# A decoder layer on one core: scores through a ring of five PSUM banks instead of four fixed ones

## The chip, the cores and the metric

The kernel runs on one core of a Trainium2 chip. The metric is the device time of one launch in microseconds, lower is better. The engines that matter here are TensorE (PE in the profile, its weight loads PEld), VectorE (DVE), ScalarE (ACT), GpSimd (POOL) and SyncE (SP), which issues the DMAs. PSUM, into which TensorE writes its results, has eight banks of 512 float32 per partition; here each holds one 128x512 block.

## The reference

Eight sequences of 512 tokens with 256 channels go through a post-norm decoder layer: self attention with 16 heads of 16 channels and a bias from a relative-position table, attention over a context, and a feed-forward layer in which each token goes to one of eight experts.

```python
qkv = x @ w_qkv.T                       # self attention
scores = einsum('bhqd,bhkd->bhqk', q, k) * scale + compute_bias(N, N, rel_bias_table)
x = layernorm(x + (softmax(scores) @ v) @ w_proj.T + b_proj)
scores = einsum('bqhd,bkhd->bhqk', x, ctx) / sqrt(256)   # cross attention, K = V = ctx
x = layernorm(x + softmax(scores) @ ctx)
e = argmax(x @ centroids.T)             # one expert of eight
x = layernorm(x + gate * ffn_e(x))
```

## The kernel before, in words

All three parts are one program written by hand: each engine has its own list of instructions, in the order of the code, and semaphores join them. The attention part is `attention`, and its lists are `tensor_program`, `scalar_program`, `vector_program`, `gpsimd_program` and `sync_program`.

Self attention is eight bodies (b = 0 to 7), one for each sequence, and cross attention eight more (c = 0 to 7, or n = 8 to 15). A body has 16 steps k, one for each group of four heads (k // 4) and block of 128 keys (k % 4). In a step TensorE makes four score blocks of 128 keys by 512 queries (`scores`, line 511), j = 0 to 3, one for each head. In self attention VectorE then adds the near band of the bias in place (`add_band`, line 874); ScalarE takes the exponential into SBUF (`exps`, line 781). Two steps later TensorE multiplies the four blocks by the values and sums them in another bank (`weigh`, line 523). Heads 0 and 1 of a group use the upper and lower rows of the array, and so do 2 and 3.

Block j of every step has the PSUM bank `sc[j]`. So the score of head j in step k + 1 waits until the exponential of head j in step k has read that bank:

```python
wait(pe, exped, UNITS * n + 4 * k + j - 3)     # line 510
```

The other four banks are `ot`, into which `weigh` sums (in cross attention odd groups take `ms[2]`), and `ms[0]` to `ms[2]` for side work. Side work is what TensorE does after `weigh` in a step. In self attention it is, for the next sequence, the projection to queries and keys (`project_qk`, steps 0 to 3 and 12 to 15) and to values (`project_v`, 8 to 11), and for the sequence before, the output projection (`project_out`, 4 to 7) and two transposes of the normed rows (`turn_x1`, after steps 14 and 1). In cross attention it is, for the sequence before, the transposes of the attention's result (`turn_out`, steps 3 to 6), of the normed rows (`turn_x2`, 9 and 10), the affinities to the experts (12 to 15) and a count (`count_experts`, step 1). ScalarE and VectorE read each of these results out of PSUM: `high_qk` and `low_qk` (lines 786 and 909) split a projection into a high and a low part, `high_x1` and `low_x1` (796 and 914) the turned rows, `keep_v` (791) keeps values, `add_x` (922), `add_x2` (954) and `keep_x2T` (1006) take the others. VectorE's small steps between are `turn_sums` (880), `invert_sums` (884), `divide_sums` (890) and `turn_back` (898), together `normalise`.

SyncE issues DMAs in order. In a self body it stores the low and high parts of the projection, then waits for `low_x1` to store the turned rows of two sequences back (`store_x1_parts`, line 334), and only then issues the eight loads of keys and queries for the second half of the body (`load_pair`, lines 320 and 321), which step 8 needs.

After the attention the feed-forward part runs its expert tiles from about 740 us of the span on. The diff does not touch it.

## Time and profile before

| | |
|---|---|
| median of 3 runs | 993.75 us (993.37 to 994.98) |
| profiled execution, first to last instruction | 990.2 us |
| what the runs have beyond that span | about 3.5 us (993.75 less 990.2) |
| mean granted TensorE clock | 0.957 |
| PE busy | 910.2 us (92%) |
| ACT busy | 751.9 us (76%) |
| DVE busy | 697.2 us (70%) |
| POOL busy | 333.8 us (34%) |

The execution that was profiled has no time of its own beside its span; the runs' median is 3.5 us above that span. First scores start at 32.4 us, the self bodies end at 403.6 us, the last cross step's scores start at 688.2 us. PE's busy share says little: a score matmul that waits for its bank in the middle of a group of four leaves the engine's row busy from the first to the last of them. The length of such a row, against that of a row that met no wait, shows the wait.

### The profile page before, as it was taken

Reading aid. Unit: us, or ns where it says so; the run is one execution under the profiler, and the core shown is the slowest. Engines: PE = TensorE matmul, PEld = TensorE weight load, DVE = VectorE, ACT = ScalarE, POOL = GpSimd, SP = SyncE. Lnnn points to the kernel's source line nnn. Section 1 sums busy time; section 2 is a strip of 40 time slices with the busy share of each in tenths; the row PEclk is TensorE's granted clock in tenths of the full one; section 3 lists DMA queues with packets and bytes.
Section 4 is the critical chain, followed back from the end, with each engine's and each line's share of the span. In section 5 each row is a group of like instructions: output and inputs, shape, how many; then the busy total and the mean of one; then the engine's idle time right before and its main releaser. Section 6 shows DMA issues by size and latency. Waiting matters only on the chain. (4 is left out here: it accounts for less than half of the span.)

```text
span 990.2 us, 17054 instructions
## 1 busy us (share of the span) xinstructions
PE 910.2 (92%) x5535; PEld 506.6 (51%) x5535; DVE 697.2 (70%) x1821; ACT 751.9 (76%) x1417; POOL 333.8 (34%) x349
## 2 busy tenths in 40 slices
PE   5599999999999999999999999999328999999992
PEld 2133444444444433333343334333228999999992
DVE  5277877877887887546666766657706988888883
ACT  1378788887878787899999989998018888888781
POOL 4043222231304021001021222122434667566663
PEclk9599999999999999999999999999559999999997
DMA  8987779987786959789677877960246445364561
GB/s 223 217 215 184 193 177 267 253 203 219 204 203 181 223 165 186 153 140 259 135 137 158 165 139 124 174 146 23 84 135 234 157 152 222 138 229 169 181 234 37
DMA packets 76888, 174.19 MB, mean 176 GB/s; under 512 B 16881, under 2 KB 38055, under 8 KB 66728
## 3 DMA queue, kind: packets, MB, share of 16 engines
q1 hardware_dynamic: 69960, 158.18, 64.7%
q0 software_dynamic: 6496, 14.16, 4.1%
q8 instruction: 49, 0.80, 0.4%
q14 instruction: 63, 0.52, 0.2%
q10 hardware_dynamic: 320, 0.52, 0.1%
HBM read 124.05 MB, written 53.73 MB: 180 GB/s over the span
## 5 line engine op out<-in xcount | busy, mean ns | idle before, releaser
L781 ACT ACTIVATE probs<-sc 128x512 f32<-128x512 f32 x1024 | 530.4, 611 | 110.6 <-DVE sc L874 84.2
L511 PE MATMUL sc<-qst,kst 57*128 57x512 f32 (+1 forms) x1024 | 259.3, 470 | 12.2 <-DMA qst<-s_qk 10.2
L874 DVE TENSOR_TENSOR sc<-sc,strip 128x308 f32<-128x308 f32 (+1 forms) x512 | 192.3, 429 | 98.0 <-PE sc L511 96.5
L523 PE MATMUL ot<-probs,vals 128*32 128x512 f32 x1600 | 214.8, 609 | 0.1
L511 PEld LDWEIGHTS sc<-qst,kst 57*128 57x128 f32 (+1 forms) x1024 | 118.2, 186 | 163.3 <-ACT probs L781 117.8
L1767 ACT ACTIVATE f_h_hi<-f_h_ps,par 128x384 fp32r<-128x384 f32 x104 | 60.6, 583 | 42.0 <-PE f_h_ps L1678 37.8
L1803 DVE TENSOR_TENSOR f_h_lo<-f_h,f_h_hi 128x384 fp32r<-128x384 f32 x104 | 57.9, 556 | 25.3 <-ACT f_h L1768 25.2
L1911 POOL DMA_INDIRECT out<-f_normed,f_put_ids x39 | 56.0, 1435 | 54.0 <-DVE f_normed L1838 45.2
L880 DVE STREAM_TRANSPOSE turned<-ot 128x512 f32<-128x512 f32 x50 | 35.3, 707 | 48.6 <-PE ot L523 44.3
L1898 POOL DMA_INDIRECT home<-s_x,get_ids x45 | 54.1, 1203 | 38.8 <-DMA get_ids<-s_tokens 20.0
L1342 POOL TENSOR_SCALAR veps<-mv_self 128x4 f32<-128x4 f32 x8 | 1.9, 233 | 184.7 <-DVE mv_self L932 184.7
L523 PEld LDWEIGHTS ot<-probs,vals 128*32 128x32 f32 x1600 | 31.6, 108 | 55.8 <-issue 51.9
L1768 ACT ACTIVATE f_h<-f_h_ps,par 128x384 f32<-128x384 f32 x104 | 60.0, 577 | 0.0
L523 PE MATMUL ms<-probs,vals 128*32 128x512 f32 x448 | 59.5, 604 | 0.0
L1696 PE MATMUL f_y_ps<-w_hi,f_h_hi 128*128 128x256 f32 x168 | 47.3, 281 | 1.1 <-DVE f_h_lo L1803 1.1
L1696 PE MATMUL f_y_ps<-w_hi,f_h_lo 128*128 128x256 f32 x168 | 47.3, 281 | 0.0
L1696 PE MATMUL f_y_ps<-split,f_h_hi 128*128 128x256 f32 x168 | 47.2, 281 | 0.0
L1331 POOL COPY vals<-home 128x256 f32<-128x256 f32 x32 | 12.3, 400 | 95.6 <-PE ot L523 49.7
L1678 PE MATMUL f_h_ps<-f_xn_hi,w_hi 128*128 128x384 f32 x112 | 40.0, 357 | 3.7 <-DVE f_xn_lo L1790 2.0
L1696 PE MATMUL f_y_ps<-kst,f_h_lo 128*128 128x256 f32 x144 | 40.5, 281 | 0.0
L1696 PE MATMUL f_y_ps<-qst,f_h_hi 128*128 128x256 f32 x144 | 40.5, 281 | 0.0
L1696 PE MATMUL f_y_ps<-kst,f_h_hi 128*128 128x256 f32 x144 | 40.4, 281 | 0.0
(181 smaller groups left out, 1669.7 us busy)
## 6 DMA issues: line engine op xcount, KB each, us to landing
s_qk<-w_hi SPq DMA_DIRECT2D x32, 512.0 KB, 7.3
strip<-in_w_all SPq DMA_DIRECT2D x16, 1024.0 KB, 8.6
f_raw<-in_w_all SPq DMA_DIRECT2D x14, 1024.0 KB, 6.1
s_x<-x SPq DMA_DIRECT2D x8, 1026.0 KB, 11.8
kst<-s_qk SPq DMA_DIRECT2D x32, 256.0 KB, 6.2
qst<-s_qk SPq DMA_DIRECT2D x32, 256.0 KB, 7.4
s_x_parts<-split SPq DMA_DIRECT2D x16, 512.0 KB, 3.1
kst<-s_ctx_parts SPq DMA_DIRECT2D x32, 256.0 KB, 6.2
```

The costliest lines, as they stand in the source:

```text
L511: nc.tensor.matmul(sc[j][:], kst[at:at + rows, i, P * c:P * c + P], qst[at:at + rows, i, :], start=True, stop=True).then_inc(scored, 1)
L523: last = nc.tensor.matmul(sums_bank(n, g)[32 * j:32 * j + 32, :], vals[:, c, 4 * g + j, :], probs[:, k % KEPT, j, :], start=(c == 0), stop ...
L781: nc.scalar.activation(probs[:, k % KEPT, j, :], sc[j][:], ACT.Exp, scale=scale).then_inc(exped, 1)
L874: nc.vector.tensor_tensor(sc[j][:, lo:hi], sc[j][:, lo:hi], band_backwards(rank_of(4 * g + j), at, hi - lo), ALU.add).then_inc(biased, 1)
L880: nc.vector.transpose(turned[:].rearrange("p q f -> p (q f)"), sums_bank(n, g)[:]).then_inc(ot_read, 1)
L1678: last = nc.tensor.matmul(h_ps[f % H_BANKS][:], w[s][:, 0, F * d + P * f:F * d + P * f + P], x[s][:, d, :], start=(n == 0), stop=(n == len ...
L1696: last = nc.tensor.matmul(y_ps[t][:], x[at][:, some], w[s][:, 1, col], start=(f == 0 and n == 0), stop=(f == FC - 1 and n == 2))
L1767: nc.scalar.activation(h_hi[at][:], h_ps[f % H_BANKS][:], ACT.Relu, bias=bias).then_inc(h_hi_ready, 1)
L1768: nc.scalar.activation(h[at][:], h_ps[f % H_BANKS][:], ACT.Relu, bias=bias).then_inc(h_full, 1)
L1803: nc.vector.tensor_tensor(h_lo[at][:], h[at][:], h_hi[at][:].bitcast(F32), ALU.subtract).then_inc(h_ready, 1)
L1898: nc.gpsimd.indirect_dma_start(out=rows[s][:, t, :], out_offset=None, in_=rows_of, in_offset=bass.IndirectOffsetOnAxis(ap=get_ids[s][:, ST ...
L1911: nc.gpsimd.indirect_dma_start(out=out_rows, out_offset=bass.IndirectOffsetOnAxis(ap=put_ids[:, STEP * t:STEP * t + 1].bitcast(U32), axis= ...
```

## The change

The score blocks and the turned rows of `turn_x1` now take seats in one ring of five banks `sc[0]` to `sc[4]`, in the order in which TensorE makes them. A block waits for whatever sat five seats before: an exponential (`exped`), or for a turned block its `low_x1` (`xt_lo`). `ms` has two banks left. In self attention `project_qk`, `project_v` and `project_out` all alternate between `ms[0]` and `ms[1]`, half by half. In cross attention all side work has `ms[0]`, and `ms[1]` takes the odd groups' sums; so `turn_out` waits for the `add_x2` before it (in the last sequence it alternates with `sc[4]`), and the second `turn_x2` for the first `keep_x2T`. On VectorE `low_x1` moves between the first two and the last two bands of its step, and the first `keep_x2T` moves ahead of a `normalise`.

TensorE, self attention, around the transposes after step 14 of body 1 (`ident`); `sc` are score banks, `ms` side banks. Before:

```order
L607 MATMUL ms2<-ident,x1 128x128 x4
L511 MATMUL sc0<-qst,kst 128x512
L511 MATMUL sc1<-qst,kst 128x512
L511 MATMUL sc2<-qst,kst 128x512
L511 MATMUL sc3<-qst,kst 128x512
```

The same place after the change:

```order
L637 MATMUL sc2<-ident,x1 128x128 x4
L549 MATMUL sc3<-qst,kst 128x512
L549 MATMUL sc4<-qst,kst 128x512
L549 MATMUL sc0<-qst,kst 128x512
L549 MATMUL sc1<-qst,kst 128x512
```

The order of TensorE's instructions is the same; only banks moved, and with them the waits.

VectorE, self attention, steps 2 and 3 of a body (bands `sc<-sc,strip`; `split<-ms` is `low_x1`). Before:

```order
L874 TENSOR_TENSOR sc<-sc,strip 128x308 x2
L884 RECIPROCAL rden<-turned 128x16
L874 TENSOR_TENSOR sc<-sc,strip 128x308 x2
L890 TENSOR_TENSOR normed<-turned,rden 128x16x16
L914 TENSOR_TENSOR split<-ms,split 128x512
L874 TENSOR_TENSOR sc<-sc,strip 128x218 x2
```

After:

```order
L903 TENSOR_TENSOR sc<-sc,strip 128x308 x2
L943 TENSOR_TENSOR split<-sc,split 128x512
L913 RECIPROCAL rden<-turned 128x16
L903 TENSOR_TENSOR sc<-sc,strip 128x308 x2
L919 TENSOR_TENSOR normed<-turned,rden 128x16x16
L903 TENSOR_TENSOR sc<-sc,strip 128x218 x2
```

`low_x1` moved from behind step 2's last band and the division to the middle of its bands; in step 15 it moves likewise.

VectorE, cross attention, steps 8 to 10 of a body (`xb<-ms0` is the first `keep_x2T`, the four rows from the transpose of `ms` to `onrm` a `normalise`). Before:

```order
L990 BN_STATS stats_h<-x2 128x6 x2
L993 BN_AGGR mv_h<-stats_h 128x2 x2
L880 STREAM_TRANSPOSE turned<-ms2 128x512
L884 RECIPROCAL rden<-turned 128x16
L890 TENSOR_TENSOR normed<-turned,rden 128x16x16
L898 STREAM_TRANSPOSE onrm<-normed 128x512
L1006 COPY xb<-ms0 128x512
```

After:

```order
L1019 BN_STATS stats_h<-x2 128x6 x2
L1022 BN_AGGR mv_h<-stats_h 128x2 x2
L1035 COPY xb<-ms0 128x512
L909 STREAM_TRANSPOSE turned<-ms1 128x512
L913 RECIPROCAL rden<-turned 128x16
L919 TENSOR_TENSOR normed<-turned,rden 128x16x16
L927 STREAM_TRANSPOSE onrm<-normed 128x512
```

The copy now stands ahead of the four instructions of `normalise`.

The diff, cut to its core:

```diff
+SEATS = 5
...
-        sc = [ctx.enter_context(nc.psum_tensor(f"sc{i}", [P, N], F32)) for i in range(4)]
+        sc = [ctx.enter_context(nc.psum_tensor(f"sc{i}", [P, N], F32)) for i in range(SEATS)]
         ot = ctx.enter_context(nc.psum_tensor("ot", [P, N], F32))
-        ms = [ctx.enter_context(nc.psum_tensor(f"ms{i}", [P, N], F32)) for i in range(3)]
+        ms = [ctx.enter_context(nc.psum_tensor(f"ms{i}", [P, N], F32)) for i in range(2)]
...
+        def turn_place(b, i):
+            return BLOCKS * (b + 1) + 14 if i == 1 else BLOCKS * (b + 2) + 1 if b < B - 1 else BLOCKS * B + 15
+        turn_places = sorted(turn_place(b, i) for b in range(B) for i in range(2))
+        def turns_before(at):
+            return sum(place < at for place in turn_places)
+        def seat(n, k, j):
+            return 4 * (BLOCKS * n + k) + j + turns_before(BLOCKS * n + k)
+        def turn_seat(b, i):
+            at = turn_place(b, i)
+            return 4 * (at + 1) + turns_before(at)
+        turn_seats = {turn_seat(b, i): 2 * b + 1 - i for b in range(B) for i in range(2)}
+        def bank_of(n, k, j):
+            return sc[seat(n, k, j) % SEATS]
+        def wait_for_seat(pe, number):
+            left = number - SEATS
+            if left in turn_seats:
+                pe.wait_ge(xt_lo, turn_seats[left] + 1)
+            elif left >= 0:
+                pe.wait_ge(exped, left + 1 - sum(other < left for other in turn_seats))
...
         def sums_bank(n, g):
-            return ot if n <= B or g % 2 == 0 else ms[2]
+            return ot if n <= B or g % 2 == 0 else ms[1]
...
         def turned_x1(b, i):
-            return (ms[0] if b == B - 1 and i == 0 else ms[2])[:]
+            return sc[turn_seat(b, i) % SEATS][:]
+        def turned_sums(c, t):
+            return sc[SEATS - 1] if c == B - 1 and t % 2 else ms[0]
...
                 for j in range(4):
                     at, i = spot(4 * g + j)
-                    wait(pe, exped, UNITS * n + 4 * k + j - 3)
-                    nc.tensor.matmul(sc[j][:], kst[at:at + rows, i, P * c:P * c + P], qst[at:at + rows, i, :],
+                    wait_for_seat(pe, seat(n, k, j))
+                    nc.tensor.matmul(bank_of(n, k, j)[:], kst[at:at + rows, i, P * c:P * c + P], qst[at:at + rows, i, :],
                                      start=True, stop=True).then_inc(scored, 1)
...
             def project_qk(b, i, d):
                 if d == 0:
-                    if i == 0:
-                        wait(pe, ld_xT, 16 * min(b, 1))
-                        if b == 2:
-                            pe.wait_ge(w_halved, 1)
-                        wait(pe, qk_lo, 4 * b - 1)
-                    elif i == 1:
-                        wait(pe, qk_lo, 4 * b)
-                    elif i == 2:
-                        pe.wait_ge(qk_lo, 4 * b + 1)
-                        wait(pe, out_read, 2 * (b - 1))
+                    if i < 2:
+                        if i == 0:
+                            wait(pe, ld_xT, 16 * min(b, 1))
+                            if b == 2:
+                                pe.wait_ge(w_halved, 1)
+                        wait(pe, qk_lo, 4 * b - 1 + i)
+                        if b == 1:
+                            pe.wait_ge(v_nat, i + 1)
+                    elif b == 0:
+                        pe.wait_ge(qk_lo, i - 1)
                     else:
-                        pe.wait_ge(qk_lo, 4 * b + 2)
-                        wait(pe, v_nat, 2 * b + 1 if b > 0 else 0)
+                        pe.wait_ge(v_nat, 2 * b + i - 1)
...
             def project_v(b, i, t):
-                if t == 0 and i == 0:
-                    pe.wait_ge(qk_lo, 4 * b + (4 if b == 0 else 2))
-                if t == 0 and i == 1:
-                    wait(pe, out_read, 2 * b - 3)
+                if t == 0:
+                    pe.wait_ge(qk_lo, 4 * b + (3 if b == 0 else 1) + i)
+                    wait(pe, out_read, 2 * (b - 2) + 1 + i)
...
-                    last = nc.tensor.matmul(ms[1 + i][:, C * t:C * t + C], x[:, d, tok:tok + P], w[:, d, 2 * C:3 * C],
+                    last = nc.tensor.matmul(ms[i][:, C * t:C * t + C], x[:, d, tok:tok + P], w[:, d, 2 * C:3 * C],
...
                 if t == 0:
                     pe.wait_ge(on_ready, PAIRS * (b + 1))
-                    wait(pe, xt_lo, 2 * b)
-                if t == 2:
-                    wait(pe, qk_lo, min(4 * (b + 2) + 1, 4 * B))
-                bank = (ms[2], ms[0])[t // 2]
+                if t % 2 == 0:
+                    pe.wait_ge(qk_lo, min(4 * (b + 2) + 1 + t // 2, 4 * B))
+                    wait(pe, out_read, 2 * (b - 1) + 1 + t // 2)
+                bank = ms[t // 2]
...
             def turn_x1(b, i):
                 pe.wait_ge(have_x1, b + 1)
-                if i == 1:
-                    wait(pe, v_nat, min(2 * (b + 2) + 2, 2 * B))
-                    pe.wait_ge(out_read, 2 * b + 1)
-                elif b < B - 1:
-                    pe.wait_ge(xt_lo, 2 * b + 1)
-                else:
-                    pe.wait_ge(out_read, 2 * B)
+                wait_for_seat(pe, turn_seat(b, i))
...
-                wait(pe, added, NC * c + max(t - 1, 0))
+                wait(pe, added, NC * c + (t if c < B - 1 else max(t - 1, 0)))
                 for pair in range(PAIRS):
-                    last = nc.tensor.transpose(ms[t % 2][:, P * pair:P * pair + P], onrm[:, pair, P * t:P * t + P], ident[:])
+                    last = nc.tensor.transpose(turned_sums(c, t)[:, P * pair:P * pair + P], onrm[:, pair, P * t:P * t + P], ident[:])
...
             def turn_x2(c, i):
                 pe.wait_ge(have_x2, c + 1)
-                pe.wait_ge(added, NC * c + 3 + i)
+                wait(pe, x2_read, 2 * c + i)
                 for t in range(NC):
-                    last = nc.tensor.transpose(ms[i][:, P * t:P * t + P], x2[:, t, P * i:P * i + P], ident[:])
+                    last = nc.tensor.transpose(ms[0][:, P * t:P * t + P], x2[:, t, P * i:P * i + P], ident[:])
...
             def end_self_early(b, k):
                 if k == 2:
+                    if b > 0:
+                        low_x1(b - 1, 0)
                     invert_sums(b, G - 1)
+                if k == 15:
+                    low_x1(b, 1)
...
                 if k == 2:
                     divide_sums(b, G - 1)
-                    if b > 0:
-                        low_x1(b - 1, 0)
...
-                if k == 15:
-                    low_x1(b, 1)
-                    if b == B - 1:
-                        low_x1(b, 0)
+                if k == 15 and b == B - 1:
+                    low_x1(b, 0)
...
+                    if k in (10, 11):
+                        keep_x2T(c - 1, k - 10)
                     if k in (7, 10, 14):
                         normalise(n, (7, 10, 14).index(k))
                     if k == 8:
                         norm_x2(c - 1)
                     if k == 9:
                         stats_of_x2(c - 1, range(0, 2))
-                    if k in (10, 11):
-                        keep_x2T(c - 1, k - 10)
```

The parts left out follow with the bank that these functions give; in `weigh`, the wait for `xt_lo` at the first use of `ms` for odd groups' sums is one for `out_read`.

## Rows read from the trace of the kernel before

**Rows 1.** The waits of the whole run: engine, line, releaser: us in total, times, longest.
```profile
PEld sc L511 <- ACT probs L781: 117.8, 301, 1.6
...
ACT probs L781 <- DVE sc L874: 84.2, 109, 10.9
```

**Rows 2.** Stage table; columns: stretch, us, PE, PEld, DVE, ACT, POOL busy, PEclk, DMA, GB/s.
```profile
219.84:266.23 46.39, 46.30 (x266) 20.25 (x265) 37.34 (x99) 37.38 (x73) 12.33 (x13) 1.00 0.79 205
359.04:403.55 44.51, 43.18 (x218) 15.74 (x217) 35.89 (x96) 34.25 (x66) 8.57 (x9) 0.92 0.69 166
512.34:547.85 35.51, 35.51 (x228) 13.71 (x227) 23.73 (x76) 32.68 (x66) 8.75 (x13) 1.00 0.77 149
```

**Rows 3.** Line 511 alone, one stretch for each of the sixteen bodies.
```profile
32.40:81.34 48.94, 17.53 (x65) 7.91 (x66) 0.87 0.90 216
...
219.84:266.23 46.39, 15.48 (x65) 7.04 (x65) 1.00 0.79 205
...
359.04:403.55 44.51, 21.03 (x65) 9.13 (x65) 0.92 0.69 166
...
512.34:547.85 35.51, 15.72 (x65) 7.34 (x65) 1.00 0.77 149
...
sum 658.10, PE 259.33 PEld 118.13; mean PE 16.21 PEld 7.38
```

**Rows 4.** Timeline, self body 4: start us, us, engine, line, what, [idle before <-releaser].
```profile
248.25 1.09 ACT L781 ACTIVATE probs<-sc 128x512 f32<-128x512 f32 x2 [0.34 <-DVE sc L874]
...
248.52 1.36 PE L511 MATMUL sc<-qst,kst 57*128 57x512 f32 x4
...
249.39 0.18 PEld L511 LDWEIGHTS sc<-qst,kst 57*128 57x128 f32 x1 [0.31 <-ACT probs L781]
...
251.73 0.73 PE L511 MATMUL sc<-qst,kst 57*128 57x512 f32 x4
```

**Rows 5.** Timeline, self body 4, around its second load of keys and queries.
```profile
226.04 2.39 POOL L1368 TENSOR_TENSOR ctxT<-ctxT,ctx_hi 128x1024 fp32r<-128x1024 f32 x1
...
227.91 0.81 DVE L890 TENSOR_TENSOR normed<-turned,rden 128x256 f32<-128x256 f32 x1
...
228.64 0.68 DVE L914 TENSOR_TENSOR split<-ms,split 128x512 fp32r<-128x512 f32 x1
...
229.35 0.36 SPq L334 DMA_DIRECT2D s_x_parts<-split  x1
...
229.81 1.71 SPq L320 DMA_DIRECT2D kst<-s_qk  x1
...
239.40 0.41 DVE L890 TENSOR_TENSOR normed<-turned,rden 128x256 f32<-128x256 f32 x1
...
242.92 0.19 PEld L511 LDWEIGHTS sc<-qst,kst 57*128 57x128 f32 x2 [0.42 <-DMA qst<-s_qk]
```

**Rows 6.** Timeline, self body 7.
```profile
366.34 1.54 DVE L890 TENSOR_TENSOR normed<-turned,rden 128x256 f32<-128x256 f32 x1
```

**Rows 7.** Timeline, cross body 11, three steps.
```profile
520.63 0.44 PE L621 MATMUL ms<-ident,onrm 128*128 128x128 f32 x2
...
521.00 0.73 PE L511 MATMUL sc<-qst,kst 48*128 48x512 f32 x4
521.11 0.79 DVE L954 TENSOR_TENSOR xr<-ms,ctxT 128x64 f32<-128x64 f32 x4 [0.35 <-PE ms L621]
521.54 4.09 ACT L781 ACTIVATE probs<-sc 128x512 f32<-128x512 f32 x8 [0.42 <-PE sc L511]
...
522.66 0.44 PE L621 MATMUL ms<-ident,onrm 128*128 128x128 f32 x2
...
523.03 1.12 PE L511 MATMUL sc<-qst,kst 48*128 48x512 f32 x4
```

**Rows 8.** Timeline, cross body 11, steps 9 and 10.
```profile
533.59 0.66 PE L628 MATMUL ms<-ident,x 128*128 128x128 f32 x4
...
535.86 0.65 DVE L1006 COPY xb<-ms 128x512 f32<-128x512 f32 x1
```

More of the change, by code:

```diff
@@ L659, in count_experts @@
                 every = chosen[:].rearrange("p t e -> p (t e)")
-                nc.tensor.matmul(ms[1][:, 0:NC * E], earlier[:], every, start=True, stop=True)
-                nc.tensor.matmul(ms[1][:, NC * E:2 * NC * E], ones[:], every, start=True, stop=True).then_inc(pre_mm, 1)
+                nc.tensor.matmul(ms[0][:, 0:NC * E], earlier[:], every, start=True, stop=True)
+                nc.tensor.matmul(ms[0][:, NC * E:2 * NC * E], ones[:], every, start=True, stop=True).then_inc(pre_mm, 1)
             def end_self(b, k):
@@ L702, in peek @@
                 wait(pe, exped, UNITS * n)
+                wait(pe, xt_lo, turns_before(BLOCKS * n))
                 for pair in range(PAIRS):
@@ L780, in exps @@
                         wait(act, summed, BLOCKS * n + k - KEPT + 1)
-                    nc.scalar.activation(probs[:, k % KEPT, j, :], sc[j][:], ACT.Exp, scale=scale).then_inc(exped, 1)
+                    nc.scalar.activation(probs[:, k % KEPT, j, :], bank_of(n, k, j)[:], ACT.Exp, scale=scale).then_inc(exped, 1)
             def high_qk(b, i):
@@ L790, in keep_v @@
                 wait(act, v_ready, G * b)
-                nc.scalar.activation(vnat[:, 2 * i:2 * i + 2, :].rearrange("p t c -> p (t c)"), ms[1 + i][:], ACT.Copy).then_inc(v_nat, 1)
+                nc.scalar.activation(vnat[:, 2 * i:2 * i + 2, :].rearrange("p t c -> p (t c)"), ms[i][:], ACT.Copy).then_inc(v_nat, 1)
             def high_x1(b, i):
@@ L873, in add_band @@
                     dve.wait_ge(scored, UNITS * b + 4 * k + j + 1)
-                    nc.vector.tensor_tensor(sc[j][:, lo:hi], sc[j][:, lo:hi], band_backwards(rank_of(4 * g + j), at, hi - lo),
+                    bank = bank_of(b, k, j)
+                    nc.vector.tensor_tensor(bank[:, lo:hi], bank[:, lo:hi], band_backwards(rank_of(4 * g + j), at, hi - lo),
                                             ALU.add).then_inc(biased, 1)
@@ L921, in add_x @@
                 two = slice(2 * i, 2 * i + 2)
-                nc.vector.tensor_tensor(xr[:, two, :], (ms[2], ms[0])[i][:].rearrange("p (t c) -> p t c", t=2), xb[:, two, :], ALU.add).then_inc(out_read, 1)
+                nc.vector.tensor_tensor(xr[:, two, :], ms[i][:].rearrange("p (t c) -> p t c", t=2), xb[:, two, :], ALU.add).then_inc(out_read, 1)
             def take_stats(b, i):
```

13 lines of the change are left out of this document (5 added, 8 removed).

## The prediction

> **What bounds the kernel now.** I read the waits of the whole run first, then a stage table, then line 511 by bodies, then single steps. In the waits, the longest one in which TensorE stands is its score weight load behind the exponential, 117.8 us in 301 waits; ScalarE in turn stood 84.2 us behind VectorE's bands [rows 1]. Both are ends of one loop: score, band, exponential, bank free, next score. The stage table says that no engine fills a self body of 46.39 us: DVE and ACT are busy 37.3 us each; PE's 46.30 includes its waits. In a cross body of 35.51 us ACT is busy 32.68 us [rows 2].
>
> How much of PE's busy time is waiting is read from line 511. Four scores that meet no wait make a row of 0.73 us, in self and in cross attention [rows 4, 7]. Sixteen such rows are 11.7 us. Line 511 takes 15.48 us in self body 4, so 3.8 us of that body is waiting between scores; the other steady bodies are alike. It takes 15.72 us in a cross body (4.0 us waiting), 17.53 in body 0 and 21.03 in body 7, and 259.33 in all sixteen [rows 3]. 259.3 less 16 times 11.7 is 72 us. That is the ceiling of what a fifth bank can give, and a little too high, since stretches at the lower clock (mean granted 0.87 and 0.92 in bodies 0 and 7) are in it.
>
> **What one more bank changes in a step.** The row of step 10 in body 4 is 1.36 us long [rows 4]: 0.63 of waiting. Its fourth score's weight load starts at 249.39, just behind the end of step 9's fourth exponential (248.25 + 1.09 = 249.34). With five seats it waits for the third instead. Exponentials in a row follow each other by 0.50 us (eight last 4.09, two 1.09 [rows 4, 7]; 3.00 over six), so one lasts 0.59, and the third ends at 248.84. An unwaited fourth score starts about 0.33 after its row's start, here at 248.85 (an estimate from the 0.73 row). So the wait of 0.54 would be gone, but the step itself comes 0.2 sooner, because the step before loses its wait too, and 0.25 is left.
>
> **Self bodies.** I went so through the sixteen steps, with the durations of the rows. Waits are left in three: step 3, because `low_x1` (0.68 us, [rows 5]) now stands ahead of step 2's last two bands and holds their exponentials back by 0.6, of which the ring gives 0.50 back but PE's earlier arrival takes 0.3 to 0.4 again; and steps 10 and 14, behind steps 9 and 13, where VectorE puts statistics or norms between bands. I count 0.5, 0.35 and 0.35 (0.1 of each because a score that comes late runs without its partner in the other rows of the array): 1.2 us of the 3.8. Each of bodies 1 to 6 saves 2.6 us, 15.6 us in all. From below: nothing, if VectorE falls behind by as much as PE gains; from above 3.8 each.
>
> This needs the keys and queries of the second half in time. At 242.92 the score load of step 8 ended a wait of 0.42 us on that DMA [rows 5]: the load has no slack today. It is issued at 229.81, behind the store of turned rows at 229.35, which waited for `low_x1` (228.64 + 0.68 = 229.32); SP has nothing else left to wait for there. As `low_x1` moves ahead of two bands (estimate 0.4 each), a reciprocal and the division of 0.81, it ends about 1.7 us sooner after the start of step 2, and step 2 itself starts 0.3 sooner, step 0 having lost its wait. The load then lands 21.1 us after the body's start instead of 23.1, if it takes the same 13.1 us (242.92 less 229.81). Of the 2.6 us saved I count 1.0 in steps 0 to 7, so PE reaches step 8 at 22.1. So the moved `low_x1` pays for itself: the cover is 1.0 us thin. If it is gone, each first half keeps its 23.1 us, which costs five bodies 1 us each.
>
> **Bodies 0 and 7.** Body 0 has 5.8 us of waiting rows, some 1.8 of it the lower clock at its start (estimate: its first three steps at 1.2 GHz), and steps 4 to 7 without side work; I take 3 of it. Body 7 has no projection to make, so PE meets the ring in most steps: 9.3 us. VectorE is busy 35.89 us there and becomes its bound; of that 1.1 is one division that lasted 1.54 us instead of 0.41 [rows 5, 6]. A fall of the granted clock to 1.2 GHz in this body (mean 0.92, about 7 of 44.5 us [rows 2]), after a stretch in which PE mostly waited, costs up to 3.5 us. If the fall goes with its waits, the body ends near 38; if it stays, near 41. I take 5 us saved, between 3.5 and 6.5.
>
> Both long divisions ran beside POOL's 2.39 us operation on the context and ended after it: 227.91 to 228.72, POOL's ended at 228.43 [rows 5]. After the change the division of step 2 starts about 0.7 us later, behind `low_x1`, when POOL is done, and should take its 0.41. The Trainium skill (SBUF — State Buffer, section SBUF: two separate sides) says that of a GpSimd operation and a VectorE operation with two SBUF inputs, whichever starts second is blocked until the first ends; the two rows agree with that. By it the sum would hold as it stands; were it a mere slowing in proportion, body 7 would keep about 0.5 us of the 1.1.
>
> **Cross bodies.** PE without waits needs 35.51 less 4.0, 31.5 us. ACT needs about as much: 64 exponentials at 0.50 us are 32.0 [rows 7]. They do not meet step by step. A step with side work takes PE 2.03 us (521.00 to 523.03), one without 1.66 (521.00 to 522.66, the start of the side work), ACT 2.0. Today PE waits at the fourth score for the exponential before, starts the next step late, and ACT then idles: 0.42 us at 521.54. With a fifth seat the wait ends 0.50 sooner, and ACT no longer runs dry in most steps. What is left is at most 2.0 less 1.66, 0.34 us, in each of six steps without large side work, in which PE catches up and meets the ring again. I count 1.7 us over PE's 31.5: 33.2 instead of 35.5, 2.3 saved. From below nothing, from above 35.5 less 32.0, 3.5. The first cross body (with projections out and three turns) and the last I take alike: eight times 2.3 is 18.4 us.
>
> The price of side work in one bank: the second to fourth `turn_out` now wait for the `add_x2` before. It ends at 521.11 + 0.79 = 521.90; the next transposes start at 522.66 [rows 7]: 0.76 us of slack, so nothing. Queued behind that wait are the next step's scores, then ACT. The second `turn_x2` waits for the first copy, which today ends at 536.51, 2.92 after the first transposes at 533.59 [rows 8], while PE would want to go on 2.2 after them. The copy moved ahead of four instructions that take VectorE 2.2 us; it would end about 1.2 after the transposes. So nothing again, and 0.3 us in the last body, whose tests stand ahead of the copy. From below both prices are zero, from above what the last rival says. The waits of self attention's side banks are on readers one or more steps older: nothing. No instruction is added.
>
> **The sum.** 3 + 15.6 + 5 + 18.4 = 42.0 us. The profiled span is 990.2 us, the runs' median 993.75, 3.5 above it, and nothing in the change touches what lies around the span or the expert part. 993.75 less 42.0: 951.8 us.
>
> **Rivals.**
> *The load of keys and queries holds each first half.* For it: no slack at 242.92, and DMA busy shares of 0.69 to 0.79 over whole bodies that get shorter. Against: what SP waited for is moved. 42.0 less 5: 957 us; if loads also slow in the denser cross bodies, 965.
> *Half of it only:* ACT and VectorE answer later than the step sums say, because any side operation now hits a fuller loop. 21 us saved: 973 us. For it: 84.2 us of ACT behind bands [rows 1].
> *The bank was not what binds.* The waiting only moves to the next link, as each engine is in order. Then about 992 us. Against it: in step 10 the wait ends 0.05 us behind the exponential that the ring replaces. The Trainium skill (TensorE: Matmul & The Clock Gate, section HAM oscillation — how this bites in real kernels) tells of a kernel that got nothing from doubling its PSUM buffers once its loop had been reordered; by that 993.75 would stay. There the waits had been on DMA; here 301 are on the bank.
> *More:* nearly all waits go, and the clock no longer falls in body 7: 58 us saved, 936 us.
> *Slower: one side bank in cross attention.* Three `turn_out` and one `turn_x2` in each of seven bodies, 28 places, wait for VectorE, which works in order and has 23.73 us of other work in the body [rows 2]. It turns the result once each place stands 1.5 us (42.0 / 28), so once the reader ends 2.3 us later than in [rows 7]; at 2 us each it is 993.75 - 42.0 + 56, 1008 us. Against: the 0.76 us and the moved copy.
>
> **How the numbers follow.** Forecast 0.60, load rival 0.13, half 0.09, bank does not bind 0.07, more 0.06, slower 0.05. The range 938 to 968 us holds the forecast (its own range is 940 to 962), the load rival and part of the two beside them. A difference under 0.2% (2 us) can't be told from none here. Faster by more: 0.60 + 0.13 + 0.09 + 0.06 and a third of 0.07, 0.90; within: 0.04; slower: 0.06.
>
> **What will show it.** Line 511's total falls from 259 to about 215 us, and the weight load's wait for the exponential from 118 to under 70. A steady self body takes 43.8 us, a cross body 33.2. Step 3, 10 and 14 keep waits, and the load of step 8 lands before it is needed. The store behind `low_x1` is issued about 7.6 us after the body's start, not 9.5. It is wrong if self bodies stay near 46, if step 8 waits for its DMA by over a microsecond, or if `turn_out` rows show waits for `add_x2`.

## The result and the profile after

The changed kernel takes 963.4 us (median of 4 runs, 956.46 to 966.9), the kernel before beside it 994.37 (4 runs, 993.37 to 996.24). The ratio is 0.9666, with a 95% interval from 0.9622 to 0.9710. That is 31 us faster. 42 were forecast, so 11 are missing, and most of this study looks for them. The execution that was profiled is one of the slower of the four: 966.03 us, its span 964.2. A run lies about 2 us above its own span (1.8 to 2.1), not 3.5, so the profiled execution of the kernel before (span 990.2) was a little faster than the median of its runs. The differences of spans below are against that execution.

The waits of the whole run, as in [rows 1] (engine, tile, line, releaser: us in total, times, longest). Line 549 is what line 511 was, 809 was 781, 903 was 874:

```profile
PEld sc L549 <- ACT probs L809: 88.5, 210, 1.1
...
ACT probs L809 <- DVE sc L903: 68.5, 103, 15.5
...
PEld ms L648 <- DVE xr L983: 20.5, 22, 2.4
```

The wait for the exponential fell from 117.8 us to 88.5, and ScalarE's wait for bands from 84.2 to 68.5. The third row is `turn_out` behind `add_x2`; such waits were 5.9 us in 7 places before.

Line 549 alone, by bodies, as in [rows 3] (stretch, us, PE and PEld busy, granted clock, DMA share, GB/s): bodies 0, 4, 7 and 11, and all sixteen.

```profile
36.15:80.88 44.73, 15.55 (x64) 6.54 (x65) 0.92 0.98 214
...
217.14:260.70 43.56, 12.81 (x64) 5.73 (x65) 1.00 0.87 218
...
347.84:387.71 39.87, 17.98 (x64) 7.58 (x65) 1.00 0.77 186
...
494.88:528.41 33.53, 13.36 (x64) 5.91 (x64) 1.00 0.82 157
...
sum 629.65, PE 220.09 PEld 97.41; mean PE 13.76 PEld 6.09
```

A self body without waits has 11.7 us here; body 4 has 12.81 where it had 15.48, and body 11 has 13.36 where it had 15.72. The total fell by 39.2 us, from 259.33 to 220.09. So the score rows lost most of what was forecast (44). The span of this execution fell by only 26.0 (990.2 to 964.2).

Step 10 of body 4, the example of [rows 4] (start us, us, engine, line, what, [idle before <-releaser]):

```profile
244.25 1.06 PE L549 MATMUL sc<-qst,kst 57*128 57x512 f32 x4
...
244.81 0.18 PEld L549 LDWEIGHTS sc<-qst,kst 57*128 57x128 f32 x1 [0.27 <-ACT probs L809]
```

The row is 1.06 us long where it was 1.36. By the working of the prediction the wait of the fourth score was 0.54 and is 0.23 (244.81 less 244.25 and 0.33); the forecast said 0.25. In body 4 only steps 3, 10 and 14 keep a wait, the three that were named.

The start of the first scores and the lengths of the bodies, each read from the first score row of a body, in four executions. The column "forecast" is what the sum took off each part, the columns behind it what the trace lost against the trace of before:

| part | before, us | forecast saved | first execution | second (again) | third (again2) |
|---|---|---|---|---|---|
| start of the first scores | 32.40 | 0 | -3.75 | -2.82 | 0.02 |
| body 0 | 48.94 | 3.0 | 4.21 | 4.85 | 4.09 |
| body 1 | 45.78 | 2.6 | **-2.68** | **-1.54** | 2.80 |
| bodies 2 to 6 | 231.93 | 13.0 | 13.43 | 13.09 | 10.53 |
| body 7 | 44.51 | 5.0 | 4.63 | 4.64 | 4.63 |
| eight cross bodies, to the last step's scores | 284.69 | 18.4 | **10.04** | 15.73 | 15.71 |
| behind them | 301.95 | 0 | 0.08 | -0.71 | 0.59 |
| sum | 990.2 | 42.0 | 26.0 | 33.2 | 38.4 |

Steady self bodies take 43.5 to 43.6 us (43.8 forecast), undisturbed cross bodies 9 to 14 take 33.1 to 33.7 (33.2 forecast). What is missing in the first execution lies in four places, which the table and the single rows show: the start, body 1, and cross bodies 10 (37.35 us) and 12 (35.04).

In step 0 of body 1, 6.65 us long where it was 2.68, TensorE wants the activations of sequence 2 for its projection. SyncE issued their load late in body 0 (first row), it landed at 83.83, and GpSimd then had to split it:

```profile
72.71 0.47 SPq L452 DMA_DIRECT2D x<-in_xT  x1
...
83.88 0.61 POOL L1433 CAST x_hi<-x 128x512 fp32r<-128x512 f32 x1 [8.85 <-DMA x<-in_xT]
84.58 1.26 POOL L1435 TENSOR_TENSOR x_lo<-x,x_hi 128x512 fp32r<-128x512 f32 x1
...
85.95 0.29 PEld L598 LDWEIGHTS ms<-x_hi,split 128*128 128x128 f32 x1 [4.26 <-issue]
85.98 0.76 PE L598 MATMUL ms<-x_hi,split 128*128 128x512 f32 x1 [3.38 <-POOL x_lo L1435]
```

TensorE waited 3.38 us, and step 1 is longer too, since the granted clock was low behind that wait: 0.56 in the stretch from 84 to 88 us, close to the 1.2 GHz level.

```profile
84.00:88.00 4.00, 2.02 (x5) 1.30 (x7) 0.00 (x0) 0.00 (x0) 3.59 (x4) 0.56 0.49 188
```

In body 10 the next normed rows (`norm_x2`) wait until the store of the last ones has read the tile; that store was issued at 461.05 and took 17.2 us. In body 12 VectorE waits 2.44 us for a write of the list of tokens before it can overwrite the places, and TensorE's second `turn_out` behind it:

```profile
461.05 0.38 SPq L390 DMA_DIRECT2D s_x<-x  x1
...
478.34 1.38 DVE L997 TENSOR_SCALAR x<-xr,mv,rstd 128x256 f32<-128x256 f32 x4 [3.84 <-DMA s_x<-x]
...
538.96 0.17 DVE L1079 TENSOR_SCALAR place_i<-place 128x4 int32<-128x4 f32 x1 [2.44 <-DMA s_tokens<-ids,place_i]
...
539.93 0.20 PEld L648 LDWEIGHTS ms<-ident,onrm 128*128 128x128 f32 x2 [2.44 <-DVE xr L983]
```

All of these are transfers that the change does not touch (what carries the wait of body 12 on to TensorE is the new side bank, see below). The theory to test: the seat gave what was forecast, and bodies shorter by 2 to 5 us left such transfers without the slack that had hidden them. The rivals: the waits were an accident of that execution; or the gain is not the seat's but comes from the moved instructions.

### The profile page after: what moved, and what is told of

The parts are those of the page before. It is cut to its first block and busy times, and to the rows that moved or that the text cites. A ratio compares the mean times of both kernels' runs of the same rounds, so it can differ in the third digit from the quotient of the medians.

```text
span 964.2 us, 17047 instructions
## 1 busy us (share of the span) xinstructions
PE 871.4 (90%) x5535; PEld 486.4 (50%) x5535; DVE 696.9 (72%) x1821; ACT 748.3 (78%) x1417; POOL 335.0 (35%) x349
## 5 line engine op out<-in xcount | busy, mean ns | idle before, releaser
L809 ACT ACTIVATE probs<-sc 128x512 f32<-128x512 f32 x1024 | 528.8, 628 | 89.1 <-DVE sc L903 68.5
L549 PE MATMUL sc<-qst,kst 57*128 57x512 f32 (+1 forms) x1024 | 220.1, 458 | 17.2 <-DMA qst<-s_qk 15.4
L549 PEld LDWEIGHTS sc<-qst,kst 57*128 57x128 f32 (+1 forms) x1024 | 97.4, 186 | 138.7 <-ACT probs L809 88.5
L1927 POOL DMA_INDIRECT home<-s_x,get_ids x45 | 53.9, 1197 | 39.6 <-DMA get_ids<-s_tokens 20.4
L561 PEld LDWEIGHTS ot<-probs,vals 128*32 128x32 f32 x1600 | 31.6, 108 | 63.0 <-ACT probs L809 35.0
L1824 DVE TENSOR_TENSOR qst<-f_raw,kst 128x1024 fp32r<-128x1024 f32 x28 | 34.4, 1229 | 8.7 <-ACT kst L1771 8.7
```

The source lines that it names most:

```text
L549: nc.tensor.matmul(bank_of(n, k, j)[:], kst[at:at + rows, i, P * c:P * c + P], qst[at:at + rows, i, :], start=True, stop=True).then_inc(sc ...
L561: last = nc.tensor.matmul(sums_bank(n, g)[32 * j:32 * j + 32, :], vals[:, c, 4 * g + j, :], probs[:, k % KEPT, j, :], start=(c == 0), stop ...
L809: nc.scalar.activation(probs[:, k % KEPT, j, :], bank_of(n, k, j)[:], ACT.Exp, scale=scale).then_inc(exped, 1)
L1927: nc.gpsimd.indirect_dma_start(out=rows[s][:, t, :], out_offset=None, in_=rows_of, in_offset=bass.IndirectOffsetOnAxis(ap=get_ids[s][:, ST ...
```

## Experiments

The first four kernels ran beside each other on one chip, with the kernel before at 996.47 us (17 runs); the next four on another, before at 994.56 (23 runs); the last three got one run each on a third, before at 993.17. So ratios to before are compared across groups.

**The changed kernel again (again).** No edit.

> The changed kernel once more, for a second trace. Theory (late transfers): the fifth seat gave what was forecast, and some 10 us came back at transfers whose slack the shorter bodies used up. Then step 0 of body 1 is again over 5 us long, because the activations for the sequence after next land about 47 us after body 0's start; the waits behind the store of the normed rows in cross bodies (body 10) and behind the places' write (body 12) may fall in other bodies; median 960 to 966 us. Rival (accident): these waits belonged to that one execution; body 1 takes 43.6 us like its neighbours and the time is near 952.

962.05 us (5 runs, 958.86 to 963.84), ratio 0.9657 (0.9626 to 0.9688); the profiled execution took 958.86. Body 1 is long again, 47.32 us, with a step 0 of 5.67. The waits in cross bodies 10 and 12 are gone, with nothing in their place. So the cross waits of the first trace were chance; body 1 was not, so far.

**The old wait on the new banks (old_wait).**

```diff
-                    wait_for_seat(pe, seat(n, k, j))
+                    number = seat(n, k, j)
+                    if True:
+                        if number - SEATS in turn_seats:
+                            wait_for_seat(pe, number)
+                        wait(pe, exped, UNITS * n + 4 * k + j - 3)
+                    else:
+                        wait_for_seat(pe, number)
```

> The changed kernel, but every score also waits as it did before, for the exponential four scores back; banks, side work and moved instructions are those of the change. Theory (the seat is what gave): row lengths of the scores go back to about 259 us in all, self bodies to 46.4, cross bodies to 35.5, step 0 of body 1 to under 3.2 us since nothing is late any more; 988 to 998 us. Rival 1 (the moved instructions gave part): under 985. Rival 2 (fewer side banks cost something that the seat hid): over 998.

995.27 us (10 runs), ratio 0.9985 (0.9953 to 1.0016): the whole gain is gone. The score rows, line 555 here, take what they took before (259.33 in [rows 3]):

```profile
sum 654.97, PE 258.23 PEld 117.26; mean PE 16.14 PEld 7.33
```

So it is the fifth seat that gives, and the rest of the change, side work in fewer banks included, comes to nothing that can be measured (the interval ends at 0.16% slower). Cross bodies are at 35.5, self bodies at 46.53, and body 1 takes 45.77 with no long step: with longer bodies the load of sequence 2 is in time. One step is worse than before: step 3 takes 3.47 us where it was 2.96, which shows what the moved `low_x1` costs the bands behind it if there is no spare seat; step 4 gives most of it back (2.72 instead of 3.25). Body 7 takes 42.02 rather than 44.51 and keeps a granted clock of 1.00, so about half of its 4.63 us did not need the seat. All of that half lies in step 4, which ran at the lower clock before (6.26 us) and takes 3.78 in old_wait as in the changed kernel. The moved `low_x1` alone does not give it: in low_early_alone, below, the mean clock of body 7 is 0.92 as before and step 4 takes 5.69. So it takes the banks and their waits, alone or with the move; which, no run separates.

**The old wait in cross attention alone (old_wait_cross).** The same edit with `if n >= B` in place of `if True`.

> The old wait in cross bodies alone. Theory: self bodies as changed (43.6, with the long step 0 of body 1), cross bodies back to 35.5 and without waits on stores or places in body 10 and 12; against the changed kernel's 963.4 that is about 8 times 2 us more and some 4 us of such waits less: 973 to 980 us. Rival (cross attention's gain was small, ScalarE being the bound): 966 to 970.

974.87 us (4 runs), ratio 0.9772 (0.9732 to 0.9813). Self bodies keep 43.5, body 1 its loss (46.94), cross bodies take 35.5. The medians divide the gain: 20.4 us from self attention (995.27 less 974.87) and 12.8 from cross attention (974.87 less 962.05).

**`low_x1` back in its old places (low_late).**

```diff
                 if k == 2:
-                    if b > 0:
-                        low_x1(b - 1, 0)
                     invert_sums(b, G - 1)
-                if k == 15:
-                    low_x1(b, 1)
...
                     divide_sums(b, G - 1)
+                    if b > 0:
+                        low_x1(b - 1, 0)
...
+                if k == 15:
+                    low_x1(b, 1)
```

> The changed kernel with the low parts of the turned rows back in their old places, behind the last band (and behind the division in step 2). Theory (the move pays for the second half's load): the store behind it is issued 1.9 us later, the keys and queries of step 8 land as much later, and the slacks of 1.71, 0.04, 0.41, 1.73, 1.12 and 1.79 us in bodies 2 to 7 don't cover it: 0.2 + 1.9 + 1.5 + 0.2 + 0.8 + 0.1 is 4.7 us slower, 967 to 970 us. Rival 1 (the load is hidden anyway): 963. Rival 2 (the seat that the turned rows hold comes free too late as well, 0.5 us or more in steps 3 and 0 of each body): 973 and more.

971.57 us (6 runs, 959.6 to 972.28), ratio 0.9718 (0.9673 to 0.9762), by the medians 9.5 us slower than the changed kernel beside it; as one of the six runs took only 959.6, that figure is uncertain by several us. The rows are clearer: body 4 takes 44.84 us instead of 43.56. Its step 2 is 3.71 us long (2.55 in the changed kernel), and the rows say why; the load of step 8 isn't what holds it:

```profile
229.38 0.68 DVE L943 TENSOR_TENSOR split<-sc,split 128x512 fp32r<-128x512 f32 x1
230.09 0.36 SPq L372 DMA_DIRECT2D s_x_parts<-split  x1
230.12 0.30 PEld L549 LDWEIGHTS sc<-qst,kst 57*128 57x128 f32 x4 [1.52 <-DVE split L943]
230.12 0.73 PE L549 MATMUL sc<-qst,kst 57*128 57x512 f32 x4 [1.08 <-DVE split L943]
...
243.56 0.31 PEld L549 LDWEIGHTS sc<-qst,kst 57*128 57x128 f32 x4 [0.33 <-DMA qst<-s_qk]
```

The turned rows sit in the ring now, five seats ahead of the first score of step 3, and that score waits for `low_x1`. In the waits of the whole run (engine, tile, line, releaser: us in total, times, longest) the matmuls stand behind it in 13 places:

```profile
PE sc L549 <- DVE split L943: 11.1, 13, 2.5
```

In the changed kernel no matmul has such a wait, only three weight loads, 2.7 us in all. The store is issued 1.64 us later after the body's start than in the changed kernel (9.22 against 7.58), but as PE is late as well, the load costs almost nothing. That is the path of rival 2, with 971.57 a little under its 973; the theory that I had put first (967 to 970) had the wrong path.

**`low_x1` early in the kernel before (low_early_alone).** The same move, on four fixed banks.

> The kernel before, with only the low parts of the turned rows moved to the middle of their step's bands. Theory: with four fixed score banks no score waits for them; the load of the second half lands 1.5 us sooner and the wait of up to 0.4 us in step 8 goes, but step 2's last bands come later: within 2 us of before. Rival (the move is what gave, the bank only took part): 8 us or more faster.

992.59 us (12 runs), ratio 0.9982 (0.9964 to 1.0001): no difference that can be told. Step 3 of bodies 2 to 6 takes 3.46 to 3.48 us, as in old_wait. The move is worth nothing alone and some 9 us with the ring.

**The load of sequence 2 sooner (x_early).**

```diff
+                if b == 0:
+                    sp.dma_start(later_xT, io["xT"][2].rearrange("(c p) n -> p c n", p=P)).then_inc(ld_xT, 16)
                 store_ctx(b)
                 load_pair(b + 1, 0)
...
-                if b < B - 2:
+                if 0 < b < B - 2:
```

> The changed kernel with one transfer issued sooner: in body 0, SyncE issues the load of the activations for sequence 2 ahead of the store of the split context, about 53 us into the span instead of 72. Theory (that load is what is late in step 0 of body 1): it lands before 70 us, step 0 of body 1 falls from 5.7 or 6.6 us to about 2.6, step 1 from 3.8 or 4.2 to 3.0, body 1 from 47.3 or 48.5 to 43.6; 4 us faster than the changed kernel, 957 to 960. Rival (body 0 is bound by the DMA engines as a whole, share 0.98): what lands sooner pushes the keys of body 1 later, body 0 grows by as much as body 1 shrinks, 961 to 964.

955.16 us (6 runs, 951.3 to 958.23), ratio 0.9605 (0.9580 to 0.9629), where the changed kernel had 0.9657: some 5 us faster, and 1.8 us below the 957 to 960 expected. The load is issued at 53.32, lands at 64.2, and GpSimd has the split done before body 1 begins. Body 1 as a whole (PE, PEld, DVE, ACT, POOL busy, clock, DMA share, GB/s):

```profile
80.98:123.93 42.95, 42.95 (x262) 18.45 (x261) 36.49 (x99) 36.75 (x72) 10.43 (x11) 1.00 0.83 206
```

42.95 us instead of 47.32 or 48.46, no gap in PE, the clock never falls, and body 0 (45.35) is at most 1.3 us longer than in the changed kernel (44.09 in the second execution). Of that, 1.1 us lies in its steps 0 to 2, which are over at 47.8 us, before the moved load is issued. So the rival, that body 0 pays as much as body 1 gains, falls.

**Four transfers mended, after and before (mended, before_mended).** Beside x_early: `load_pair(b, 1)` ahead of `store_x1_parts(b - 2, 0)`; `place_i` in two buffers; and the normed rows stored in two halves:

```diff
+            def store_x2_first(c):
+                sp.wait_ge(have_x2, c + 1)
+                sp.dma_start(scratch["x2"][c].rearrange("(c p) n -> p c n", p=P)[:, :, 0:C], x2[:, :, 0:C]).then_inc(st_x2a, 16)
...
-                wait(dve, st_x2, 16 * c)
+                wait(dve, st_x2a, 16 * c)
```

> The changed kernel with four edits on transfers: the load of sequence 2's activations sooner (as x_early), the load of a self body's second half ahead of the store of the turned rows, the store of the normed rows in cross attention in two halves (the next normed rows wait for the first alone, which is issued half a body sooner), and two buffers for the places. Theory (late transfers took what the forecast lacks): 4 us from body 1, about 1 from step 8 of the self bodies, 0 to 5 from waits in cross bodies; 953 to 958, near the 951.8 forecast. Rival (more and smaller packets, and the DMA engines are what is short): 960 or more.

> The same four edits in the kernel before. Theory: its longer bodies hide these transfers, so nothing or little comes of it: 0 to 2 us faster than before. Rival (the edits are good by themselves, and the shorter bodies have nothing to do with it): 6 us or more faster.

mended: 954.52 us (5 runs, 951.24 to 955.46), ratio 0.9586 (0.9562 to 0.9609), the fastest kernel here with x_early beside it, and 2.7 us above the forecast of 951.8. before_mended: 992.23 (12 runs), ratio 0.9975 (0.9954 to 0.9996). The same edits are worth 0.4 to 4.6 us on the long bodies and about 7 on the short ones (0.9657 less 0.9586, uncertain by 4). The two overlap; the traces tell them apart, as body 1 stays at 45.8 us in before_mended and falls to 42.95 in mended. Most of the 7 is x_early's 5; between x_early and mended the intervals overlap. The second half's load lands 2.8 to 4.2 us ahead of need in five of six bodies (0.04 to 1.79 in the changed kernel's first execution); in body 3 it still comes 0.4 us late, for a reason that stands with the prediction's account below. Body 0 is 47.86 us long in mended, and 1.9 of that is a step 12 of 4.67 us: a division of VectorE fell beside an operation of GpSimd and lasted 3.22 us instead of 0.42.

```profile
65.98 3.45 POOL L1435 TENSOR_TENSOR w_qkv_lo<-home,split 128x1536 fp32r<-128x1536 f32 x1
66.49 3.22 DVE L928 TENSOR_TENSOR normed<-turned,rden 128x256 f32<-128x256 f32 x1
```

That the two edits for cross attention help is not shown: of the six traces with short cross bodies and without these edits, the waits that they remove lengthened bodies in one.

**The start (before_again, again2, shifted).** Not touched by any edit, yet in the traces up to here the first scores started at 31.6 to 32.7 us in the kernels with long bodies and at 34.2 to 36.2 in those with short ones.

> The kernel before once more, for its start. In the traces so far the first scores start at 31.6 to 32.7 us in the four with long bodies and at 34.2 to 36.2 in the six with short self bodies, though nothing that runs until then is changed: the same loads, issued at the same times, land later. Theory A (the start goes with the kernel): first scores at 31.5 to 33 us again. Theory B (it varies from execution to execution): anywhere from 31.5 to 36.5.

> The changed kernel a third time, on the same chip as before_again. Theory A: first scores at 34.5 us or later. Theory B: anywhere. Step 0 of body 1 is over 5 us long a third time; waits behind stores in cross bodies may or may not be there.

> The changed kernel with one unused scratch tensor of 4.1 MB ahead of the others in memory, so that all scratch tensors lie elsewhere. Theory (the start depends on where the scratch tensors lie, which differs between programs): first scores move by over a microsecond from the 34.5 to 36.2 of the changed kernel. Otherwise they stay, and placement of the scratch tensors is not the cause.

before_again: first scores at 32.17, its one run 990.26 us. again2: 32.38, so the changed kernel can start as early as the one before; and this time body 1 takes 42.98 us, with no long step, which the expectation missed. Its one run takes 953.62, against 951.8 forecast. shifted: 36.37, with a long step 0 in body 1 (6.18), 958.11 us; so placement of the scratch tensors did not take the late start away, though one execution can't settle it where the same program starts at 32.4 or 36.2. The stretch from 16 to 31 us, in which the first keys and queries are loaded; columns as above; first before, then the changed kernel's first execution, then again2:

```profile
16.00:31.00 15.00, 4.67 (x19) 3.11 (x17) 1.31 (x2) 1.79 (x3) 1.08 (x3) 0.78 0.92 182
```

```profile
16.00:31.00 15.00, 5.39 (x20) 3.35 (x19) 2.25 (x5) 2.39 (x4) 1.08 (x3) 0.85 0.93 148
```

```profile
16.00:31.00 15.00, 4.23 (x18) 2.96 (x16) 1.10 (x2) 1.79 (x3) 1.08 (x3) 0.79 0.93 196
```

The DMA engines are as busy (0.92 to 0.93), but move 148 GB/s in the late start and 182 or 196 in the early ones. Where that happens, the load of sequence 2 also lands later after body 0's start: 47.7 us (83.83 less 36.15) and 46.4 in the first two executions, 44.3 in again2, 44.9 before. So the loss in body 1 takes both: a body 0 shorter by 4 us, and slow transfers in the first 80 us (the sum stands below). Of the eight traces with the changed waits in self attention, seven start late (34.2 to 36.4 us) and one early; the five with long bodies (before, before_again, before_mended, low_early_alone and old_wait) all start early. Since again2 is the changed kernel word for word, the late start is not fixed by the program; why it came so much more often with short bodies stays open.

## Why the prediction was right, and where it was wrong

**What bounds it: right.** That the bank was the link that binds was the first claim, and old_wait shows it: with the old wait the gain is zero. The ratio of 0.9666 is that of a loop whose waits were on the bank. The Trainium skill's kernel that gained nothing from doubled PSUM buffers (TensorE: Matmul & The Clock Gate, section HAM oscillation — how this bites in real kernels) is another case: its waits had been on DMA.

**Self bodies 2 to 6: right to 0.5 us in two executions, 2.5 short in the third.** 13.4 and 13.1 us against 13.0, with the waits left in steps 3, 10 and 14 as named, and 10.5 in again2. The agreement is partly luck: a steady body saved 2.8 us where 2.6 was taken, and body 3 less. The price of the moved `low_x1` was put into the wrong place, though. I wrote that it "pays for itself" by the load of step 8. The store behind it was indeed issued 7.58 us after the body's start (7.6 forecast), and the load landed 21.58 after it (21.1 forecast; it took 13.53 us instead of 13.1):

```profile
224.02 0.68 DVE L943 TENSOR_TENSOR split<-sc,split 128x512 fp32r<-128x512 f32 x1
224.72 0.36 SPq L372 DMA_DIRECT2D s_x_parts<-split  x1
225.19 0.55 SPq L358 DMA_DIRECT2D kst<-s_qk  x1
225.52 0.42 DVE L919 TENSOR_TENSOR normed<-turned,rden 128x256 f32<-128x256 f32 x1
...
239.12 0.73 PE L549 MATMUL sc<-qst,kst 57*128 57x512 f32 x4
```

But the cover is 0.4 us there, not 1.0, and 0.04 to 1.79 over bodies 2 to 7. In body 3 it is used up: 0.7 us in the first execution, and in again2 2.1, with a second step at a lower clock behind it (body 3: 47.28 us). That is over the microsecond by which the prediction called itself wrong. Here it had the wait wrong: "SP has nothing else left to wait for there" holds in body 4, but in body 3 SyncE waits on, after the store of the turned rows, until its own store of the projection has landed, as the loads read what it writes. The rows of again2, and what SyncE waited for between 171 and 176 us:

```profile
164.26 2.31 SPq L338 DMA_DIRECT2D s_qk<-w_hi  x2
171.31 0.36 SPq L372 DMA_DIRECT2D s_x_parts<-split  x1
175.06 0.59 SPq L358 DMA_DIRECT2D kst<-s_qk  x1
...
187.91 0.77 PE L549 MATMUL sc<-qst,kst 57*128 57x512 f32 x4 [2.13 <-DMA qst<-s_qk]
```

```profile
SPq L346 <- DMA s_qk<-w_hi: 3.3, 1, 3.3
```

The two stores took 9.5 and 8.8 us here and 7.3 to 7.6 in body 3 of the kernel before, against 2.8 to 3.6 for the later one in bodies 2 and 4. Ahead of body 3, and there alone, SyncE issues a filling of the list of tokens, which takes 10 to 12 us; that this is what slows the stores is likely, but no run separates it. It also says why the load's earlier place in mended brought nothing in body 3.

And what the move is worth, some 9 us in low_late, comes mostly from the seat that the turned rows hold (11.1 us of waits there), which the prediction did not price.

**Body 1: wrong, the largest miss.** "Each of bodies 1 to 6 saves 2.6 us" was taken from the steady bodies. Body 1 lost 2.7 us in the first execution and 1.5 in the second, 4 to 5 us off. Taking the steady bodies' figure failed at the question what is late next: I followed one transfer, the load of the second half, and took a rival from it (957 or 965 us), but did not go through the other transfers that have a due time in a body. The profile of before had the number. GpSimd waited 2.08 us for the load of sequence 2 in body 0 and had split its first half at 79.46, which TensorE read at 83.12: 3.7 us of slack. First before, then again2:

```profile
78.03 1.43 POOL L1406 TENSOR_TENSOR x_lo<-x,x_hi 128x512 fp32r<-128x512 f32 x1
...
83.12 0.50 PE L561 MATMUL ms<-x_hi,split 128*128 128x512 f32 x1
```

```profile
77.41 1.28 POOL L1435 TENSOR_TENSOR x_lo<-x,x_hi 128x512 fp32r<-128x512 f32 x1
...
78.88 0.50 PE L598 MATMUL ms<-x_hi,split 128*128 128x512 f32 x1
```

A body 0 shorter by 4.1 to 4.9 us uses that up, and what the load lands later or sooner after body 0's start than before comes on top. In the first execution 4.2 and 2.8 make 7.0, 3.3 more than the slack, and TensorE waited 3.38; in the second 4.9 and 1.5 make 6.4, and it waited 2.75; in again2 4.1 less 0.6 is 3.5, and 0.2 us are left (77.41 + 1.28 = 78.69). So the term was wrong in two executions and came out in the third with nothing to spare. x_early gives the loss back.

**The start: 0 taken, 2 to 4 us lost** in seven traces of the eight with the changed waits in self attention. The sum has no term for the start, and no instruction there was changed; the time differs all the same, and its cause is open.

**Body 0 and body 7.** Body 0 saved 4.1 to 4.9 (3 taken). Body 7 saved 4.6 (5 taken), the fall of the clock went (1.00 in [rows 2]'s stretch after, 0.92 before), as hoped, but old_wait shows that half of this, the half that the clock cost, is not the seat's. The prediction tied the fall to the waits for the bank; in old_wait these waits are back and the fall is not, so that half of the term came by luck. The long divisions of [rows 5] are 0.42 in step 2 of bodies 2 to 6, as forecast. In body 7 it still takes 0.95 instead of the 0.41 forecast, as VectorE reaches it while GpSimd is busy:

```profile
353.65 2.37 POOL L1397 TENSOR_TENSOR ctxT<-ctxT,ctx_hi 128x1024 fp32r<-128x1024 f32 x1
...
355.36 0.95 DVE L919 TENSOR_TENSOR normed<-turned,rden 128x256 f32<-128x256 f32 x1
```

It ends at 356.31, 0.29 us behind GpSimd's 356.02; in [rows 5] it was 0.29 as well (228.72 and 228.43). That agrees with the rule of the Trainium skill (SBUF — State Buffer, section SBUF: two separate sides) that the second of the two is blocked until the first ends. In all thirteen traces 78 of these divisions lasted over 0.5 us, the longest 3.22, and every one of them ended 0.27 to 0.29 us behind an operation of GpSimd, however long that was: a wait for its end, not a slowing in proportion. A division beside GpSimd's power of 128x4 numbers kept its 0.42 (440.93 us in the first execution).

**Cross bodies: right in kind, 2.7 us too high, and 5.7 more in one execution.** 18.4 us were taken; 15.7 came in the two executions without chance waits. Most of the difference is where I took bodies "alike": the first cross body saved 1.5 and the last 1.1, not 2.3. The 10.0 of the first execution is 15.7 less the waits of bodies 10 and 12.

**One side bank: right that it costs nothing, wrong about the sign.** The prediction wanted to see no waits of `turn_out` on `add_x2`; there are 20.5 us of them. Nearly all cost nothing, which the PE rows beside show: `weigh` runs until the transposes start, and the step takes 2.03 us as before (503.23 to 505.26). The exception is the late write of body 12. The second `turn_out` there waits for an `add_x2` that stands behind it on VectorE, and TensorE itself stood 1.53 us; with the old banks that transpose had no `add_x2` of its sequence to wait for.

```profile
503.89 1.07 PE L561 MATMUL ot<-probs,vals 128*32 128x512 f32 x8
...
504.89 0.20 PEld L648 LDWEIGHTS ms<-ident,onrm 128*128 128x128 f32 x2 [0.84 <-DVE xr L983]
504.89 0.44 PE L648 MATMUL ms<-ident,onrm 128*128 128x128 f32 x2
505.26 0.33 PEld L549 LDWEIGHTS sc<-qst,kst 48*128 48x128 f32 x4 [0.17 <-issue]
```

The same holds for the 88.5 us of weight loads behind the exponential, for which "under 70" was said: a weight load's row counts from the load before it, while PE still multiplies. The score rows, 220.09 against about 215, were the right thing to look at.

**The sum.** The forecast of 951.8 is what again2 (953.6) comes near to, and, with the late transfers moved, x_early (955.2) and mended (954.5). The median missed it by 11.6 us through the start and body 1 (6.4 in the first execution, 4.4 in the second, both against no change, and 2.6 more for what body 1 should have saved), the cross bodies' 2.7, and in the first execution chance waits. 963.4 lies inside the range of 938 to 968, but outside the forecast's own 940 to 962. The measured time is nearer to the number of the rival on the load (957, or 965). That rival's path, a first half held by the load of step 8 in each body, is not what ran: step 8 was held in body 3 alone, and what came late besides was the load of sequence 2 and, in one execution, a store and a write in cross bodies.

## What to carry to other kernels

One more buffer in a loop that waits for its oldest one gives what the rows without waits promise, if nothing sits in that ring that is freed late: whatever shares the ring must have its reader moved forward. Before a body is made shorter, list every transfer with a due time in it, in the first bodies too, with issue, landing and need; those whose slack is below what the body loses become the new bound. A wait row on the weight loads is not a cost until the matmul row beside it shows a gap.

## What the runs showed of the hardware

The same first load of keys and queries, issued at the same time (19.3 to 19.9 us), took 12.3 us in again2 and 13.0 before, but 16.5 in the first execution of the changed kernel, at the same busy share of the DMA engines. So a high DMA share does not say how much is moved. And the store of the normed rows, 1026 KB, took between 10.6 and 17.2 us in cross bodies 10 to 15 of three executions of the changed kernel: a slack of 2 us on such a transfer is no cover.
